# Graph network on one core: chunk registers read once per round, one gather wait per round, a lower slot floor and a later store

### What does this kernel compute?

```python
h = jnp.maximum(_layernorm(x), 0.0)
x = x + _L0_gnn_ref(h, ...)   # two SAGE layers: h @ W_self + mean(h[src]) @ W_neigh + b, ReLU
h = jnp.maximum(_layernorm(x), 0.0)
x = x + segment_sum(h[edge_index[1]], edge_index[0])          # L1, over src
h = jnp.maximum(_layernorm(x), 0.0)
x = x + _L2_gnn_ref(h, ...)   # per relation: segment_sum(h[src] @ weight[r], dst) + h @ W.T, ReLU
h = jnp.maximum(_layernorm(x), 0.0)
x = x + segment_sum(h[edge_index[0]] * edge_weight[:, None], edge_index[1])   # L3
```

### What was edited?

Four things. The floor of a block's slot is one lower. VectorE's registers for the first chunk are loaded together at the start of a round (four, or seven in C and E) in place of one after each spread. The wait of `spreading` for gathered (or normed) rows is made once per round, at the round's first slot, for the group that the second slot waited for; in D it asks for one pair of messages more. And in phase E ScalarE issues the store of slot n where it issued that of slot n + 2. To load per round, `steps` now starts its lead-in at a multiple of four.

```diff
-                link(v.tensor_scalar(floor_[:, :], floor_[:, :], -2.0, 0.0, ALU.add, ALU.max))
+                link(v.tensor_scalar(floor_[:, :], floor_[:, :], -3.0, 0.0, ALU.add, ALU.max))
...
-        def steps(eng, stages):
+        def steps(eng, stages, begin_round=None):
+
+            def round_of(n, i, more):
+                for u in range(U):
+                    m = None if n is None else n + u
+                    if begin_round and u == 0:
+                        begin_round(i * U if n is None else n)
+                    step(m, u, i, stages, more)
...
-            for n in range(-max(s[1] for s in stages), U):
-                step(n, n % U, n // U, stages, True)
+            for n in range(-max(s[1] for s in stages) // U * U, U, U):
+                round_of(n, n // U, True)
...
             with eng.Fori(begin, last) as i:
-                for u in range(U):
-                    step(None, u, i, stages, False)
+                round_of(None, i, False)
...
-                steps(act, [(placing, 7), *of_edges, (store(act), 2)])
-            if chained:
+                steps(act, [(placing, 7), *of_edges, (store(act), 0)])
+            if norm:
                 land(act, stored, 1, 2)
-                if norm:
-                    land(act, h_stored, 1, 0)
+                land(act, h_stored, 1, 0)
...
-            chunk_registers = [dve.alloc_register(q(f"chunk{k}")) for k in range(U)]
-
-            def load_chunk(n, u):
-
-                dve.load(chunk_registers[u], ids[0:1, 2, bass.ds(n, 1)])
...
+            chunk_registers = [dve.alloc_register(q(f"chunk{k}")) for k in range(2 * U - 1 if chained else U)]
+            chunks = []
+
+            def load_chunks(n):
+
+                skip = max(0, -5 - n) if isinstance(n, int) else 0
+                wanted = chunk_registers[skip:]
+                chunks[:] = [None] * len(chunk_registers)
+                if wanted:
+                    dve.load(wanted, ids[0:1, 2, bass.ds(n + 5 + skip, len(wanted))])
+                    chunks[skip:] = [dve.snap(reg, min_val=0, max_val=T) for reg in wanted]
...
             def spreading(n, u, r):
-                if isinstance(n, int) and n == 0 and not by_act:
-                    load_chunk(n, u)
-                c0 = chunk_of(u)
+                c0 = chunks[(u - 1) % U]
...
                 if relational:
-                    until(dve, received, n + U)
-                elif u < 2:
-                    until(dve, edge_scaled if edge_norm else landed, r + 1 + u)
+                    until(dve, received, n + U + 1)
+                elif u == 0:
+                    until(dve, edge_scaled if edge_norm else landed, r + 2)
                     dve.sem_inc(taken, 1)
...
                 v.tensor_tensor(spread[:, u % 2, :, :, :], rows, picks, ALU.mult).then_inc(spread_made[u], 1)
-                if by_act:
-                    load_chunk(n + U, u)
-                else:
-                    load_chunk(n + 1, (u + 1) % U)
```

More of the change, by code:

```diff
@@ L502, in phase @@
         hot = sb(q("hot"), [128, NCH, C])
-        by_act = chained
-        if by_act:
+        if chained:
             rel, apart = sb(q("rel"), [128, U, K]), sb(q("apart"), [128, 2, K, 128])
@@ L608, in steps @@
                 with eng.Fori(1, begin) as i:
-                    for u in range(U):
-                        step(None, u, i, stages, True)
-                for n in range(begin * U, NG * U):
-                    step(n, n % U, n // U, stages, True)
+                    round_of(None, i, True)
+                for n in range(begin * U, NG * U, U):
+                    round_of(n, n // U, True)
                 begin = NG
             with eng.Fori(begin, last) as i:
-                for u in range(U):
-                    step(None, u, i, stages, False)
+                round_of(None, i, False)
         def land(eng, sems, per_use, ahead):
@@ L835, in _ @@
             v = nc.vector
-            chunk_registers = [dve.alloc_register(q(f"chunk{k}")) for k in range(U)]
-            def load_chunk(n, u):
-                dve.load(chunk_registers[u], ids[0:1, 2, bass.ds(n, 1)])
-            def chunk_of(u):
-                return dve.snap(chunk_registers[u], min_val=0, max_val=T)
+            chunk_registers = [dve.alloc_register(q(f"chunk{k}")) for k in range(2 * U - 1 if chained else U)]
[7 more added lines that the diff above has]
+                    chunks[skip:] = [dve.snap(reg, min_val=0, max_val=T) for reg in wanted]
             def relate(n, u, r):
-                if isinstance(n, int) and n < U:
-                    load_chunk(n, u)
-                c0 = chunk_of(u)
+                c0 = chunks[U - 1 + u]
                 until(dve, placed[u], r)
@@ L1047, in _ @@
             if degrees:
-                steps(dve, [(add_up, 3), (clamp, 3), (add_own, 2), (invert, 3), (average, 3), (spreading, 5)])
+                steps(dve, [(add_up, 3), (clamp, 3), (add_own, 2), (invert, 3), (average, 3), (spreading, 5)], load_chunks)
             elif relational:
-                steps(dve, [(kinds, 14, "pair"), (add_up, 3), (choose, 10, "pair"), (mix, 1), (spreading, 5)])
+                steps(dve, [(kinds, 14, "pair"), (add_up, 3), (choose, 10, "pair"), (mix, 1), (spreading, 5)], load_chunks)
             elif norm:
-                steps(dve, [(relate, 8), *early, (centre, 2), (variance, 1), (add_up, 3), *late, (total, 3), (reciprocal, 0), (last, 0), (spreading, 5)])
+                steps(dve, [(relate, 8), *early, (centre, 2), (variance, 1), (add_up, 3), *late, (total, 3), (reciprocal, 0), (last, 0), (spreading, 5)], load_chunks)
             elif sage:
-                steps(dve, [(add_up, 3), (mix, 1), (average, 3), (add_own, 2), (spreading, 5)])
+                steps(dve, [(add_up, 3), (mix, 1), (average, 3), (add_own, 2), (spreading, 5)], load_chunks)
             else:
-                steps(dve, [(relate, 8), *early, (add_up, 3), *late, (spreading, 5)])
+                steps(dve, [(relate, 8), *early, (add_up, 3), *late, (spreading, 5)], load_chunks)
 def load_weights(nc, io, keepers):
```

### What does the profiler show before the change?

One profiled execution on the slowest core, in us unless ns is written; L12 is line 12 of the kernel. 1 busy time (PEld: TensorE's weight loads), 2 busy tenths in 40 slices (PEclk: granted clock), 3 DMA queues, 4 the chain that ended last, 5 costly groups with the idle time before them and its releaser, 6 DMA issues. The chain is left out here.

```text
span 4793.1 us, 95822 instructions
## 1 busy us (share of the span) xinstructions
PE 3433.7 (72%) x16161; PEld 2471.6 (52%) x16161; DVE 3842.6 (80%) x9615; ACT 1459.8 (30%) x3623; POOL 3224.2 (67%) x2754
## 2 busy tenths in 40 slices
PE   4888888713999995555535665565999999477778
PEld 3444444412666663333324444444888888355556
DVE  6887888833999997999969888886888888477776
ACT  1222222200222220000005555553333333155556
POOL 2777777777888846777737777102888885277772
PEclk9777777756999998999989889988999999789999
DMA  1222222202555544555534444332444444244443
GB/s 41 91 92 85 93 89 94 85 2 57 149 149 148 149 138 121 156 153 154 154 98 119 126 125 126 109 101 85 117 123 122 123 123 117 79 111 113 112 112 114
DMA packets 536420, 533.49 MB, mean 111 GB/s; under 512 B 107794, under 2 KB 485906, under 8 KB 536340
## 3 DMA queue, kind: packets, MB, share of 16 engines
q1 hardware_dynamic: 255284, 252.16, 17.9%
q10 hardware_dynamic: 193248, 214.52, 13.0%
q0 software_dynamic: 87808, 66.01, 7.5%
HBM read 288.61 MB, written 243.70 MB: 111 GB/s over the span
## 5 line engine op out<-in xcount | busy, mean ns | idle before, releaser
L676 POOL DMA_INDIRECT far<-X,edges x784 | 878.7, 1121 | 430.9 <-issue 225.6
L676 POOL DMA_INDIRECT far<-Y,edges x784 | 941.5, 1201 | 328.2 <-issue 230.4
L676 POOL DMA_INDIRECT far<-H,edges x392 | 599.7, 1530 | 407.7 <-POOLq L47 288.5
L702 PE MATMUL B_ps_sum<-B_spread,B_place 128*128 128x256 f32 x1278 | 353.5, 417 | 301.0 <-DVE B_place L861 167.2
L150 POOL DMA_INDIRECT placed_dst<-load,row x392 | 400.5, 1022 | 189.1 <-issue 119.1
L150 POOL DMA_INDIRECT placed_src<-load,row x392 | 402.2, 1026 | 119.4 <-issue 119.4
L349 DVE SCALAR_TENSOR_TENSOR junk<-iota,blk,acc 128x208 f32<-128x208 f32 x784 | 332.7, 425 | 157.8 <-PE acc L211 135.5
L702 PEld LDWEIGHTS B_ps_sum<-B_spread,B_place 128*128 128x128 f32 x1278 | 241.9, 203 | 412.6 <-DVE B_place L861 232.3
L702 PE MATMUL A_ps_sum<-A_spread,A_place 128*128 128x260 f32 x1278 | 333.7, 398 | 145.7 <-DVE A_spread L870 139.3
L700 PE MATMUL C_ps_sum<-C_xb,ident 128*128 128x256 f32 x418 | 160.1, 468 | 362.6 <-issue 205.3
L702 PE MATMUL C_ps_sum<-C_spread,C_place 128*128 128x256 f32 x1254 | 349.6, 421 | 0.0
(11 more groups left out here) (250 smaller groups left out, 8248.4 us busy)
## 6 DMA issues: line engine op xcount, KB each, us to landing
D_hb<-H SPq DMA_DIRECT2D x216, 128.0 KB, 2.0
E_xb<-X SPq DMA_DIRECT2D x216, 128.0 KB
A_hb<-S SPq DMA_DIRECT2D x213, 128.0 KB, 2.2
B_hb<-S SPq DMA_DIRECT2D x213, 128.0 KB, 2.1
D_xb<-X SPq DMA_DIRECT2D x213, 128.0 KB
B_xb<-in_x SPq DMA_DIRECT2D x212, 128.0 KB
C_xb<-X SPq DMA_DIRECT2D x212, 128.0 KB
out_x<-E_agg ACTq DMA_DIRECT2D x210, 128.0 KB
```

Source lines behind the costliest of these rows:

```text
L676: nc.gpsimd.indirect_dma_start(out=far[:, c, 0:D], out_offset=None, in_=io[rows_of][0:NB * BLK, :], in_offset=bass.IndirectOffsetOnAxis(ap ...
L702: mm = nc.tensor.matmul(p[:, 0:sums], place[:, u % held, k, :], spread[:, u % 2, k, :, :].rearrange("p c d -> p (c d)"), start=(k == 0 and ...
```

### What were the times without the change?

| | |
|---|---|
| median of 3 runs | 4801.32 us (4794.96 to 4814.64) |
| profiled execution, its own time | 4794.96 us |
| its span | 4793.1 us |
| VectorE (DVE) busy | 3842.6 us (80%) |
| TensorE (PE) busy | 3433.7 us (72%) |
| GpSimd (POOL) busy | 3224.2 us (67%) |
| ScalarE (ACT) busy | 1459.8 us (30%) |
| spreads made in A, B, D, E / in C | 213 each / 209 |
| VectorE's wait for gathered rows: B_spread, A_spread, D_by_kind | 46.2, 16.6, 18.0 us |
| the same for the edge norm: C_edge_st, E_edge_st | 33.8, 101.9 us |

### What was expected?

The prediction took VectorE to bound the first four phases, and the gather, then ScalarE at 2.09 us a slot, phase E. Costs and a 10 us gain summed to near zero, +2 us: 4803 us, range 4765 to 4845 us.

### Did it help?

Run time went up by 3.2%.

| | before | after |
|---|---|---|
| median | 4801.56 us (4794.96 to 4814.64, 4 runs) | 4958.01 us (4950.54 to 4963.01, 4 runs) |
| ratio | | 1.0321 (95% interval 1.0295 to 1.0347) |
| span of the profiled execution | 4793.1 us | 4950.7 us |
| VectorE (DVE) busy | 3842.6 us | 3849.9 us |

The kernel became 3.2% slower, with VectorE's work unchanged. The phases show where.

The account below looks back on a forecast made before the run.

Parts of the forecast that it names:

- the single loads: Register loads behind a spread are hidden under it; removing three of four gains nothing inside a round.
- the lower floor: Block slot floor in all phases: should change no table, rounds staying 52 and 51.
- the later store: Phase E: the store's transfer has less slack but just fits, costing 0 to 5 us.
- the size of the batch: Loads of four or seven registers at a round's start: 0 to 0.1 us more in each of about 260 rounds, likeliest 5.
- 6.3 us of slack for the store: Phase E: three slots' length, against about 2.2 us of landing and 3.3 us for aggregate, spread, matmul and placing.
- the case that the prediction named for a slow result: Stores landing in 4 us or more: 0.5 us more per E slot, about 105 us, 4905 us; slower's chance 0.25.
- an unblocked ScalarE and fewer loads: Fewer loads and ScalarE no longer blocked may give back 10 us.
- the pace of the first four phases: VectorE sets it: in phase A one slot takes 3.09 us, its operations following each other without a gap.
- The earlier wait for gathered rows: One slot earlier, at most one 3.09 us slot per phase starting on a gather, A and B: 3 to 6 us.

### Why was the prediction wrong?

**Main cause.** The kernel became slower because VectorE's first-chunk registers are loaded together right at the loop's branch, where the sequencer's time is no longer hidden under vector work. With the single loads put back and all else as changed, the kernel took 4774.9 us in place of 4958.0. With the same load left whole but moved behind the second spread of a round, it took 4769.0 us, 0.9973 of the kernel before on the same chip, where the changed kernel stands at 1.0321; that kernel also made some register operations, 0.15 to 0.20 us a round, at other places, and their part was not tried. The changed kernel pays 0.88 us more than before in each of 52 rounds of phase A (1.90 us from a spread to the next aggregate where it was 1.02), 46 us of A's 46.8.

**What was right.** The prediction held that the single loads cost nothing behind a spread, so that removing them wins nothing: inside a round of phase A the next aggregate follows a spread after 0.88 us with a single load behind the spread, in the kernel before, and with none, in the changed one. It held that the lower floor changes no table; 213 and 209 spreads in both traces. It held that the later store costs 0 to 5 us; with single loads phase E took 621.5 us with it and 623.6 without.

**The step that failed first: the size of the batch.** The prediction gave the batch 0 to 0.1 us a round, 0 to 26 us in all, likeliest 5. It had no term for the number of registers that one load fills, though the trace of before had what was needed to ask: in phase A one register takes 0.44 us in the median, half of the 0.88 us that a spread covers, and a round's start already overran by 0.14 us. The traces show 1.26 us for four registers in A, and in the other phases 0.97 us for four and 1.63 us for seven. At the start of a round the loop's branch comes on top. The batch then cost 0.88 us in each round of A, not 0 to 0.1, and with the store alone put back the kernel still took 4899.4 us. Widened there to seven registers, the load cost phase A another 0.70 us a round for three registers. The Trainium skill says in "Runtime: NRT & Kernel Launch", section "Instruction fetch mechanics", that a register load takes about 200 ns a register even in bulk. The Trainium skill speaks there of loads from device memory at a kernel's launch; the slope here, for loads from on-chip memory, is 0.22 us a register and agrees. In "DMA: Bandwidth & Descriptors", section "Latency and other measured facts", the Trainium skill puts the floor of such a load at about 600 ns; here a load of one register took 0.305 us, and the measurement decides.

**The second: costs of phase E were priced one by one.** The prediction reckoned 6.3 us of slack for the store against some 2.2 us of landing and 3.3 us of other work, with no stall of VectorE in it. No row that it names shows the 3.3 us. In the trace of before, at 4721.1 us, aggregate, spread and matmuls take 3.7 us and a placing 0.5 us, 4.2 us in all; with the 2.2 us of landing that is 6.4 us, just over the 6.3 us. With single loads the later store was indeed waited for 77 times, 77.4 us in all where it was 6.1 us with the earlier store, while VectorE's waits for the matmuls and for gathered rows fell (from 59.1 to 33.7 us and from 83.2 to 35.9 us). So the fit was not there, and that its price of 0 to 5 us came true with single loads was luck. Nor did stores land in 4 us or more, the case that the prediction named for a slow result: the last six on the chain that ended last took 1.7 to 2.2 us. With the batch in place, the store's landing (1.96 us) and the load stand in one closed loop: landing, aggregate, load, `rel`, spread, matmul, `place` on ScalarE, store, landing, with 9.11 us from store to store for four slots at the end of the phase. With batched loads the later store cost 55.7 us (725.7 against 670.0 us), with single ones nothing (621.5 against 623.6). The batch alone cost E 46.4 us, both together 102.1 us. Of the 10 us that an unblocked ScalarE and fewer loads were to give back, the later store with single loads shows 2.1 us in E.

**What kept it from being worse.** The prediction took VectorE for the pace of the first four phases, but in D and C it also waited for others. Phase D, which took the batch of four, lost 0.8 us; VectorE waits there 109 us for TensorE's `ps_kind` with or without the batch. C, which took the batch of seven, lost 17.3 us of 64.6 us of new gaps, as VectorE's waits for ScalarE fell from 52.0 to 5.6 us. E gave back 70.8 us of its waits for gathered rows.

**A small step with the wrong sign.** The earlier wait for gathered rows was expected to cost 3 to 6 us. With only floor, wait and lead-in changed the kernel took 4781.1 us, 0.36% less than the kernel before. In phase B the last gather began 564 us behind the first in place of 579, in E 554 in place of 563. Which of the three parts does it was not tried, and stays open.

**What stays open.** With four registers behind every spread of the kernel before, phase A took 70 us more, but E 28 us less (604.7 us); what made E shorter was not tried. Nor was why the same load of four registers takes 0.97 us in the median in B and D but 1.26 us in A. Nor was TensorE's clock held apart: its granted clock was 0.98 in phase A before and after, but in E 0.88 before, 0.84 after, 0.89 with the batch alone, and 0.91 to 0.92 in the kernels with a shorter E, the one with four registers behind every spread among them. Since matmuls are links of E's loop, a part of the differences in E can be the clock's; the runs show that it went with them, not which caused which. In A it did not change, so A's 46.8 us are not the clock's.

### What carries over to other kernels?

A register load takes the sequencer's time, and in this kernel it added up with the loop's branch: price it by registers, and ask what vector work stands ahead of it to hide it. Before batching small loads, look for the place in the loop where the sequencer is already late; moving the batch by two slots took the kernel here from 1.032 to 0.997 of its old time. And a transfer whose slack "just fits" must be priced again together with every new stall in its loop.

### What did the runs show of the hardware that was not expected?

- A load from on-chip memory to VectorE's registers took 0.305 us for one register, 0.967 us for four, 1.625 us for seven (medians in phases D and E): 0.22 us for each further one. In phase A the medians were 0.44, 1.26 and 1.93 us.
- In phase A a load of four registers left a gap of 0 to 0.2 us behind a spread of 0.96 us inside a round where every slot had one, 0.41 us where one stood in the middle of a round, and 0.93 to 0.95 us beside the loop's branch, ahead of it (0.93 us) or behind it (0.94 and 0.95 us). In the middle of the round the sequencer had begun it 0.2 us before the spread itself began; behind the branch, 0.3 us after.
